# A chunked gated-slot-attention loop: the state is kept undecayed by one chunk, the suffix sums go, the output projection's halves get PSUM banks of their own

**Profile.** The page is one execution under the profiler, slowest core; times in us unless marked ns, Lnnn a source line. Parts: engine busy times, 40 slices in busy tenths (PEclk is TensorE's granted clock), DMA queues, the critical chain, the costliest instruction groups (busy, mean ns, idle before and its releaser), DMA issues.

```text
span 1468.8 us, 25176 instructions; the slowest of 8 cores (1453.0 to 1468.8 us)
## 1 busy us (share of the span) xinstructions
PE 1354.1 (92%) x8124; PEld 710.4 (48%) x8124; DVE 870.2 (59%) x1482; ACT 660.2 (45%) x1096; POOL 198.4 (14%) x225
## 2 busy tenths in 40 slices
PE   4998999788889988888987999999999999999999
PEld 2443444555565555555554444444444444444444
DVE  4765554477765677777874554455555454555542
ACT  2783233888788887878853211111122211111120
POOL 2010000122121111112221110110111110110110
PEclk9999999899999999999999999999999999999999
DMA  8688997467666666666647822334233313333222
GB/s 160 153 233 226 275 262 238 126 199 211 201 213 216 203 209 198 205 205 198 211 103 237 229 55 61 80 79 79 58 69 76 78 51 66 79 80 73 65 51 58
DMA packets 177824, 215.56 MB, mean 147 GB/s; under 512 B 108960, under 2 KB 131488, under 8 KB 176544
## 3 DMA queue, kind: packets, MB, share of 16 engines
q1 hardware_dynamic: 170768, 192.98, 46.6%
q0 software_dynamic: 6928, 20.97, 6.4%
HBM read 167.78 MB, written 29.36 MB: 134 GB/s over the span
## 4 chain that ended last, share of the span: by engine, by line
PE 67%; ACT 8%; DMA 8%; DVE 7%; issue 6%; SPq 2%; POOL 1%; DVEq 0%; ACTq 0%; POOLq 0%
PE ps L342 66%; DMA stg<-wdT 2%; ACT b_ok L1258 2%; ACT stg L1258 2%; DMA stg<-wgT 2%; DMA wf<-wfT 1%; DMA stg<-wuT 1%; DVE STf L856 1%; DVE b_ok L853 1%; PE ps L346 1%; DMA xin<-xr 1%; ACT b_e L1258 1%; DVE stB L912 1%; SPq L1686 1%; DVE nmax L984 1%
## 5 line engine op out<-in xcount | busy, mean ns | idle before, releaser
L342 PE MATMUL ps<-wgu,xnTb 128*128 128x512 fp8e4 x2048 | 447.3, 380 | 6.7 <-DVE gu L853 6.7
L342 PEld LDWEIGHTS ps<-wgu,xnTb 128*128 128x128 bf16 x2048 | 200.5, 98 | 248.6 <-issue 8.9
L1258 ACT ACTIVATE sg<-ps,ccol 128x512 f32<-128x512 f32 x128 | 86.0, 684 | 423.8 <-PE ps L342 423.7
L342 PE MATMUL ps<-wd,qT 128*128 128x512 fp8e4 x960 | 209.6, 379 | 0.0
L853 DVE TENSOR_TENSOR gu<-ps,sg 128x512 f32<-128x512 f32 x128 | 88.3, 690 | 185.8 <-PE ps L342 169.8
L342 PEld LDWEIGHTS ps<-wd,qT 128*128 128x128 bf16 x960 | 93.9, 98 | 113.3
L1258 ACT ACTIVATE stg<-stg,wsc 128x1024 f32<-128x1024 f32 x96 | 109.9, 1145 | 33.2 <-DMA stg<-wuT 13.2
L1554 POOL CAST b_s<-STf 128x512 bf16<-128x512 f32 x64 | 46.0, 722 | 416.3 <-DVE STf L856 416.3
L923 DVE TENSOR_REDUCE part<-stg 128x1 f32<-128x1024 f32 x59 | 71.6, 1219 | 48.2 <-DMA stg<-wgT 31.3
L912 DVE TENSOR_SCALAR stB<-stg 128x1024 fp8e4<-128x1024 f32 x96 | 69.1, 720 | 50.4 <-ACT stg L1258 50.0
L1086 DVE TENSOR_REDUCE ccol<-gu 128x1 f32<-128x512 f32 x128 | 87.8, 686 | 13.7 <-DVE gu L853 0.5
(11 more groups left out here) (142 smaller groups left out, 2005.3 us busy)
## 6 DMA issues: line engine op xcount, KB each, us to landing
stg<-wgT SPq DMA_DIRECT2D x64, 512.0 KB, 6.6
stg<-wuT SPq DMA_DIRECT2D x64, 512.0 KB, 5.9
stg<-wdT SPq DMA_DIRECT2D x64, 512.0 KB, 5.1
xin<-xr SPq DMA_DIRECT2D x32, 512.0 KB, 4.2
xin<-xp SPq DMA_DIRECT2D x16, 512.0 KB, 5.5
gu_s<-stB SPq DMA_DIRECT2D x64, 128.0 KB, 5.9
at_s<-b_wo SPq DMA_DIRECT2D x32, 256.0 KB, 2.3
wgu<-gu_s POOLq DMA_DIRECT2D x8, 1024.0 KB, 18.2
```

The costliest lines, as they stand in the source:

```text
L342: return e.matmul(out=out, lhsT=lhsT, rhs=rhs, start=start, stop=stop, skip_group_check=True)
L1258: return e.activation(out=out, in_=in_, func=func, **kw)
```

**Starting point.**

| what | before |
|---|---|
| time, median of 3 runs | 1472.68 us (1472.66 to 1474.17) |
| profiled execution: its time, span of its slowest core | 1470.32 us, 1468.8 us |
| spans of the eight cores | 1453.0 to 1468.8 us |
| busy share of the span: TensorE, VectorE, ScalarE, GpSimd | 92%, 59%, 45%, 14% |
| TensorE busy in 480 to 625 us (chunk loop) | 125.85 of 145 us |
| TensorE busy in 790 to 1468 us (FFN) | 667.86 of 678 us |
| decays of the 16 chunks (ScalarE, dcol), first and last start | 266.9 and 757.3 us |
| TensorE's waits of 480 to 780 us, the four longest in sum | b_s by GpSimd 10.4 us, b_wo by ScalarE 9.3, b_at by VectorE 7.8, b_qt by VectorE 5.8 |

**Task.**

```python
xn = _layernorm(x)
q, k, v = silu(xn@Wq.T), silu(xn@Wk.T), silu(xn@Wv.T)      # 4 heads of 256
f = log_sigmoid(xn@Wf.T) / 8;  s = 1 - exp(f);  gk = exp(f)
# step1:  S1 = S1*gk[None, :] + k[:, None]*s[None, :];   ok = q @ S1
qv = softmax(ok)
# step2:  S2 = S2*gk[:, None] + s[:, None]*v[None, :];   ov = qv @ S2
o = silu(ov);  attn = rms_norm(o) * g_w @ Wo.T
x = x + attn + ffn(xn)       # ffn: gate/up/down with ternary weights, 8-bit activations
```

**Modification.**

- The state tile now holds the state without the decay of the last chunk. The update uses b_st, which lies at hand already, in place of b_w, and the decay of the chunk before: STf = STf*dec(c-1) + b_st^T KV. The suffix matmuls (SL), their exponentials b_ds and the products b_w go.
- GpSimd applies the decay while it casts: from chunk 1 on each cast is a tensor_scalar with dec(c-1) as a factor per partition. The decay belongs to a 128x512 tile, so each cast is now 128x256 (16 a chunk) in place of 128x512 over two tiles (8 a chunk), and waits for one update, not two. There are three sets of decays in place of two; the last chunk's is not computed.
- In the loop the two halves of the output projection Wo_ stand one behind the other, in banks 2 and 1, ahead of up_(c, 1); before, both went through bank 7, the second behind qT_(c, 0). In the first chunk keys now come ahead of queries, and several waits name other owners of the banks.

```diff
-            def GS_(c, h):
-                spv = b_sp[:, hsl(h)]
+            def G_(c, h):
                 q.wait_ge("f_sp", 2 * c + h + 1)
...
-                mm(bank[(2, 1)[h]], UT, spv, True, True).then_inc(S["g_ps"])
...
-                mm(bank[(0, 2)[h]], SL, spv, True, True).then_inc(S["suf_ps"])
+                mm(bank[(0, 2)[h]], UT, b_sp[:, hsl(h)], True, True).then_inc(S["g_ps"])
...
-                mm(bank[UP_BANK[g]], b_w[c % 2][:, g * 128:(g + 1) * 128],
+                mm(bank[UP_BANK[g]], b_st[c % 2][:, g * 128:(g + 1) * 128],
                    b_KV[:, (g // 2) * 512:(g // 2 + 1) * 512], True, True).then_inc(S["up_ps"])
...
-            def Wo_(c, half):
-                if half == 0:
-                    q.wait_ge("ssq", c + 1)
-                else:
-                    q.wait_ge("wo", 2 * c + 1)
+            def Wo_(c, half, b):
+                if b == 7:
+                    q.wait_ge(("ssq", "wo")[half], (c + 1, 2 * c + 1)[half])
+                else:
+                    q.wait_ge(("v", "f_e")[half], 2 * (c + 2) + (0, 2)[half])
...
                 up_(c, 0)
                 F_(f, 1)
                 if w >= 0:
-                    Wo_(w, 0)
+                    Wo_(w, 0, 2)
+                    Wo_(w, 1, 1)
                 up_(c, 1)
-                GS_(f, 0)
+                G_(f, 0)
                 qT_(c, 0, 4)
-                if w >= 0:
-                    Wo_(w, 1)
                 bg((s, "wo1"))
...
-            def GS_(c, h):
+            def st_(c, h):
...
-                stt(b_w[s][:, hsl(h)], b_e[h], 1.0, b_ds[h], ALU.subtract, ALU.mult,
-                    rev=True).then_inc(S["w"])
...
-                stt(f, f, dcol[:, (c % 2) * 8 + g:(c % 2) * 8 + g + 1], bank[UP_BANK[g]],
+                stt(f, f, 1.0 if c == 0 else dec(c - 1, g), bank[UP_BANK[g]],
                     ALU.mult, ALU.add).then_inc(S["up"])
...
-                act(b_ds[h], bank[(0, 2)[h]], AF.Exp, scale=-0.125).then_inc(S["ds"])
...
+            def cast(out, c, g, o):
+                src = STf[:, g * 512 + o:g * 512 + o + 256]
+                if c == 0:
+                    return e.tensor_copy(out=out, in_=src)
+                return e.tensor_scalar(out=out, in0=src, scalar1=dec(c - 1, g), scalar2=1.0,
+                                       op0=ALU.mult, op1=ALU.mult)
...
-                e.tensor_copy(out=v3(b_s1[:, h * 512:(h + 1) * 512], 2),
-                              in_=heads(STf[:, h * 1024:(h + 1) * 1024], 2, 0)
-                              ).then_inc(S["s1c"])
+                    q.wait_ge("dc", c)
+                    q.wait_ge("up", 8 * (c - 1) + g + 1)
+                    q.wait_ge("s1_ps", 2 * (c - 1) + g // 4 + 1)
+                cast(b_s1[:, g * 256:(g + 1) * 256], c, g, 0).then_inc(S["s1c"])
```

More of the change, by code:

```diff
@@ L30 @@
     "wtot", "wmm", "wscale", "scaled",
-    "f_ps", "f_e", "f_sp", "g_ps", "suf_ps", "dc_ps", "dc", "e1", "di", "df", "ds",
[1 row of a table removed]
+    "f_ps", "f_e", "f_sp", "g_ps", "dc_ps", "dc", "e1", "di", "df",
[1 row of a table added]
     "at_ps", "at", "ok_ps", "ok", "nmax", "ex", "rinv", "qt", "qT_ps", "qT",
@@ L193, in build_nc @@
         rinv = at("rinv", 4, F32)
-        dcol = at("dcol", 16, F32)
+        dcol = at("dcol", 24, F32)
         ssq = at("ssq", 4, F32)
@@ L243, in build_nc @@
         b_di = [bt_("b_di%d" % i, 512, F32) for i in range(2)]
-        b_ds = [bt_("b_ds%d" % i, 512, F32) for i in range(2)]
         b_df = [bt_("b_df%d" % i, 1024, F32) for i in range(2)]
@@ L247, in build_nc @@
         b_st = [bt_("b_st%d" % i, 1024, BF16) for i in range(2)]
-        b_w = [bt_("b_w%d" % i, 1024, BF16) for i in range(2)]
         b_ok = bt_("b_ok", 1024, F32)
@@ L329, in stored, with dec @@
                 q.wait_ge("store%d" % i, 16 * (upto // 4))
+        def dec(c, g):
+            o = (c % 3) * 8 + g
+            return dcol[:, o:o + 1]
         KT_BANK = lambda c, h: (3, 5)[h] if c == 0 else (4, 6)[h]
-        Q_BANK = lambda c, h: (0, 2)[h] if c == 0 else (2, 0)[h]
-        K_BANK = lambda c, h: (1, 0)[h] if c == 0 else (0, 1)[h]
         UP_BANK = (6, 3, 6, 4, 3, 4, 6, 3)
@@ L442, in F_ @@
                 elif h == 0:
-                    q.wait_ge("q" if c > 1 else "k", 2 * c)
+                    q.wait_ge("q", 2 * c)
                 else:
@@ L452, in GS_ @@
                 if h == 0:
-                    q.wait_ge("v", 2 * c)
-                else:
-                    q.wait_ge("f_e", 2 * c + 2)
-                mm(bank[(2, 1)[h]], UT, spv, True, True).then_inc(S["g_ps"])
-                if h == 0:
-                    q.wait_ge("f_e", 2 * c + 1)
-                else:
-                    q.wait_ge("df", 2 * c + 1)
-                mm(bank[(0, 2)[h]], SL, spv, True, True).then_inc(S["suf_ps"])
+                    q.wait_ge("f_e", 2 * c + 1)
+                elif c == 1:
+                    q.wait_ge("v", 2)
+                else:
+                    q.wait_ge("wo", 2 * (c - 2) + 1)
+                mm(bank[(0, 2)[h]], UT, b_sp[:, hsl(h)], True, True).then_inc(S["g_ps"])
             def dc_(c):
@@ L465, in dc_ @@
                     q.wait_ge("st_out", 8)
-                else:
-                    q.wait_ge("wo", 2 * (c - 1))
-                    if c == 1:
-                        q.wait_ge("dc", 1)
+                elif c == 1:
+                    q.wait_ge("dc", 1)
+                else:
+                    q.wait_ge("ssq", c - 1)
                 q.wait_ge("f_sp", 2 * c + 2)
@@ L478, in Q_ @@
                 mixer_landed(q, 24, 8)
[L479 to L482, removed]
+                if h == 0:
+                    q.wait_ge("df", 2 * c + 2)
                 else:
                     q.wait_ge("k", 2 * c + 1)
-                b = bank[Q_BANK(c, h)]
+                b = bank[(2, 0)[h]]
                 for j in range(4):
@@ L494, in K_ @@
             def K_(c, h):
[L495 to L498, removed]
-                else:
-                    q.wait_ge("df", 2 * c + 2)
-                proj(c, K_BANK(c, h), wk, h, "k_ps")
+                if h == 0:
+                    q.wait_ge("df", 2 * c + 1)
+                elif c < 2:
+                    q.wait_ge("f_e", 2 * c + 2)
+                else:
+                    q.wait_ge("wo", 2 * (c - 2) + 2)
+                proj(c, h, wk, h, "k_ps")
             def V_(c, h):
                 if h == 0:
-                    q.wait_ge("k", 2 * c + (1 if c == 0 else 2))
+                    q.wait_ge("k", 2 * c + 2)
                 else:
-                    q.wait_ge("q", 2 * c + (2 if c == 0 else 1))
+                    q.wait_ge("q", 2 * c + 1)
                 proj(c, (1, 2)[h], wv, h, "v_ps")
@@ L556, in up_ @@
                 h = g // 4
-                q.wait_ge("w", 2 * c + h + 1)
+                q.wait_ge("st", 2 * c + h + 1)
                 q.wait_ge("v", 2 * c + h + 1)
@@ L613, in ov_ @@
             def ov_(c, g, b):
-                q.wait_ge("s2c", 4 * c + 2 * g + 2)
+                q.wait_ge("s2c", 8 * c + 4 * g + 4)
                 q.wait_ge("qT", 2 * c + g + 1)
@@ L617, in ov_ @@
                     q.wait_ge("bt" if c < NO - 1 else "qT", 2 * c + 1)
-                elif c < NO - 1:
+                elif c < NO - 2:
                     q.wait_ge("dc", c + 2)
+                elif c == NO - 2:
+                    q.wait_ge("ssq", c)
                 else:
@@ L638, in s1_tr @@
                 g = n % 2
-                q.wait_ge("s1c", 4 * (n // 2) + 2 * g + 2)
+                q.wait_ge("s1c", 8 * (n // 2) + 4 * g + 4)
                 if n < 2:
@@ L673, in Wo_ @@
                 for j in range(8):
-                    p = mm(bank[7], b_oT[c % 2][:, j * 128:(j + 1) * 128],
+                    p = mm(bank[b], b_oT[c % 2][:, j * 128:(j + 1) * 128],
                            wo[:, j * 1024 + half * 512:j * 1024 + (half + 1) * 512],
@@ L742, in tensor_program @@
             a2_sum(2 * NP - 1)
-            GS_(0, 0)
-            GS_(0, 1)
+            G_(0, 0)
+            G_(0, 1)
             dc_(0)
             for h in range(2):
+                K_(0, h)
                 Q_(0, h)
-                K_(0, h)
             for h in range(2):
@@ L775, in tensor_program @@
                 qT_(c, 1, 3)
-                GS_(f, 1)
+                G_(f, 1)
                 up_(c, 3)
-                dc_(f)
+                if f < NO - 1:
+                    dc_(f)
                 ov_(c, 0, 5)
@@ L808, in tensor_program @@
             ok_(c, 1)
-            Wo_(w, 0)
-            Wo_(w, 1)
+            Wo_(w, 0, 7)
+            Wo_(w, 1, 7)
             gu_(0, 0)
@@ L822, in tensor_program @@
             gu_(0, 4)
-            Wo_(c, 0)
+            Wo_(c, 0, 7)
             gu_(0, 5)
-            Wo_(c, 1)
+            Wo_(c, 1, 7)
             gu_(0, 6)
@@ L948, in GS_ @@
                     q.wait_ge("kt_ps", 2 * (c - 2) + h + 1)
+                    q.wait_ge("up_ps", 8 * (c - 2) + 4 * h + 4)
```

(76 more changed lines are left out.)

**After the run.** Slower: a run takes 0.70% more time than it did.

The change made the kernel slower: ratio to the kernel before 1.0070, 95% interval [1.0056, 1.0084]. It took 1482.07 to 1485.73 us, the kernel before 1472.66 to 1477.00 us; executions of either in which one die ran at a lower clock (up to 1617 us) are left out throughout. The forecast was 1465 us, with a range up to 1479.

The account below looks back on a forecast made before the run. It took TensorE, busy some 87% of the chunk loop, and what ends its short waits as the bound; about 0.5 us a step over 15 steps took 7.5 us off 1472.7, giving 1465 us, range 1453 to 1479.

Parts of the forecast that it names:

- start of the product of queries and second state: Chunk loop: query transposes and the VectorE work behind them come later, so b_qT with S2b starts some 0.8 us later.
- whole step: Chunk loop, steps of about 33 us: all terms together make each step about 0.5 us shorter, over 15 steps.
- the last update comes about 0.2 us earlier: Second half of a step, paced by VectorE: without b_w (0.89 us) the last state update comes about 0.2 us earlier.
- A stall of about 1.7 us a step for the exponential: Second output half needs bank 1, read by the second gate half's exponential: TensorE stands there about 1.7 us.
- It loses the waits of 0.95 and 1.07 us: TensorE, around the output projection: two waits of 0.95 and 1.07 us go, the latter for the first half's eviction.
- The last cast 0.3 us shorter: Behind the last update: GpSimd's last cast (0.95 us), with half the elements, about 0.3 us shorter even with the multiplication.
- the feared queue: If 16 scaled GpSimd casts take 1 us or more each, state transposes wait 1 to 2 us longer; slower 0.30.

**Why the prediction was wrong.**

The kernel became 0.7% slower because the second half of the output projection was moved ahead of the transposes of the scaled queries (b_qt). Two runs show it from both sides. They, and the kernels beside them, have plain copies in place of the transposing transfers, which left the time of the kernel before where it was (1.0012, interval 0.9981 to 1.0043). With both halves back in bank 7, the second behind the query transposes, and all else of the change kept, the kernel took 0.9846 of the time before; with the whole change it took 1.0040. With the second half alone moved in the kernel before, it took 1.0181. So the move costs about 1.7 to 1.9% (25 to 28 us), and the state part (undecayed state, no suffix sums, finer casts) gains about 1.5 to 1.7%. The change added up a large gain and a larger loss.

In the profiled executions the move makes a step of the changed kernel 2.3 us longer (31.97 to 34.29, with copies). Of this 1.3 us lie ahead of the product of queries and second state, all of it waiting of TensorE (3.02 to 4.29 us). The other 1.1 us lie behind that product; there TensorE waits no longer than without the move (0.65 and 0.44 us), but its clock is at the lower level for 3.48 us in place of 0.49.

The forecast added up one step. It stands here beside the kernel before and the changed one, as means of steps 2 to 15 on all cores of one profiled execution each; a step starts with its first product of queries and keys.

| in a step | forecast | measured, us |
|---|---|---|
| start of the product of queries and second state | 0.8 us later | 16.72 to 17.39, 0.67 later |
| end of the last state update | 0.2 us earlier | 25.60 to 26.23, 0.63 later |
| from there to the end of the last cast | 0.3 us shorter | 0.96 to 0.86, 0.10 shorter |
| whole step | 0.5 us shorter | 33.23 to 34.06, 0.83 longer |

- **"... the last update comes about 0.2 us earlier": the step that failed.** With the product 0.8 us later, this asked for 1.0 us won back between that product and the last update, because VectorE no longer makes b_w there. On the mean nothing was won: 8.88 us before, 8.84 after. From the product to the step's end TensorE's idle time did fall, from 1.30 to 0.46 us, but its busy time rose from 15.22 to 16.21 us with the same number of matmuls, for the clock was at the lower level for 3.05 us of it in place of 0.55. In the steps that ran at the upper level throughout (48 of 112 before, 26 after) the stretch did become 0.8 us shorter (8.94 to 8.13). But in them the product came 1.0 us later (15.84 to 16.88), and they too grew, from 32.29 to 32.62 us. They are not the same steps in both kernels, so this comparison is rough; by it the sum has the wrong sign without the clock too, by a smaller amount.
- **The clock had no term in the sum.** It stood at the lower level for 61.4 us of a core's loop in place of 32.9, now often through the key projection (mean matmul 425 ns against 379 in 480 to 770 us). An estimate from these times: 2.5 us more at half the clock behind the product cost up to 1.25 us a step. The Trainium skill, page "TensorE: Matmul & The Clock Gate", section "A second HAM failure mode: psum-queue depth-cycling", describes a kernel in which many short pauses between groups of matmuls make the clock fall and rise again. The trace agrees: the granted clock was 0.62 behind a stretch with waits of 1.73, 1.18 and 0.46 us. With the halves back to back in banks 7 and 2, without the stall, the lower level was 62.3 us (31.6 with the old placing) and the kernel took 0.9902; five useless matmuls in the empty place brought it to 32.4 us and the profiled loop from 486.3 to 480.1 us. The timed ratios of these two runs (0.9902 and 0.9905) do not separate, so the clock's share of the time is an estimate from traces and not settled. It also differs with the kernel: with the second half alone moved in the kernel before, the loop grew by 20.5 us with only 6.8 us more at the lower level.
- **A stall of about 1.7 us a step for the exponential: right.** It measured 1.63 us on the mean, 1.73 in the step shown. With the halves still back to back, but in banks that wait for nothing, 1.4% (about 20 us) came back.
- **"It loses the waits of 0.95 and 1.07 us": they changed place.** On the mean TensorE had waited 0.97 us a step for b_qt and 1.03 for ScalarE's eviction of the first half. The second is gone and the first 0.45, but the wait for b_qT, VectorE's copy of the transposed queries, grew from 0.14 to 1.26. Before, the wait for the eviction had covered that copy, and the second half had covered the making of the second b_qt; moved ahead, it leaves that time empty. Ahead of the product of queries and second state TensorE's waits grew from 2.95 to 4.19 us a step; the 0.8 us of the forecast came near because its busy time there fell too (13.77 to 13.20, the suffix matmuls among it). Even without the stall these waits were no shorter than with the old placing (3.06 and 3.02 us, with copies): the move saves no waiting. VectorE, which must make the second update before that copy, stood 46.4 us for TensorE in front of the updates, 0.3 us before.
- **The last cast 0.3 us shorter: too much, and the feared queue did not come.** The last cast of a step took 0.67 us on the mean in place of 0.83. TensorE's wait for GpSimd's casts fell from 0.86 to 0.21 us a step, so the scaled casts were not the way to a slower kernel.
- **The state part was undersized.** With the projection as it was, it gained about 24 us (0.9846 against 1.0012 for the same copies in the kernel before). In the traces a step became 1.5 us shorter (33.46 to 31.97), the product of queries and second state came 0.7 us earlier (16.93 to 16.20), and the last update 1.5 us earlier (25.82 to 24.27). How the 24 us divide among the dropped products and the finer casts was not tried; nor were plain casts with the rest of the change.

**What to carry to other kernels.**

A wait that a move takes away is a gain only if nothing else had run under it: ask which engine was working then, and what will fill that time on the waiting one. Here a dense block of matmuls between two short products that depend on another engine was worth keeping there even though it waited a microsecond itself. Idle time taken out of a stretch is no gain either if its matmuls then run at the lower clock: here 0.84 us of waiting went and 0.99 us of busy time came. And when a change has two parts, price and run each alone: here one gained 1.5% and the other lost more.

**What the runs showed of the hardware.**

Waits of 1.73, 1.18 and 0.46 us, with short products and transposes between them, were followed by TensorE's lower level (1.00 in 587 to 599 us, 0.62 in 599 to 608 us) in the changed kernel; TensorE was busy for 8.30 of the 12 us ahead. With the second half in its old place, 8.81 of 11.5 us busy, the clock stayed at 1.00. With the halves back to back in banks 7 and 2, 9.81 of 12 us busy (606 to 618 us), it fell all the same (0.62 in 618 to 627 us), so the busy time ahead does not tell these three steps apart. A full key projection of eight matmuls took 2.96 us at the lower level, 1.89 us at the upper.

A scaled cast of 128x256 on GpSimd took 0.48 us in its median, a plain one of 128x512 0.61 us, and a plain one of 128x256 0.40 us: half the elements took about two thirds of the time, and the scaling another 0.08 us.
